# Attention's row sums inverted by a logarithm, an exponential and one refining step instead of two reciprocals

### What does this kernel compute?

```python
scores = jnp.einsum('btqhd,btkhd->bthqk', qh, kh) / math.sqrt(dh)
scores = scores + key_bias[None, :, None, None, :]
attn = jax.nn.softmax(scores, axis=-1)
out = jnp.einsum('bthqk,btkhd->btqhd', attn, vh).reshape(B, T, L, c)
out = out @ w_out.T + b_out
```

### What was edited?

The two reciprocals of 128x128 in slots 11 and 12 go. In slot 11 ScalarE takes the logarithm of the 128x256 row sums into recip and then the exponential of its negative, ahead of that slot's probabilities. In slot 12 VectorE multiplies row sums and first inverse into product, then makes (product - 2) x inverse, which is the refined inverse with its sign turned. The division in slot 13 multiplies by -1 as well.

```diff
-INVERT_AT, DIVIDE_AT, PROJECT_AT, Y_AT, Y_STATISTICS_AT = (11, 12), 13, 15, 16, 17
+LOGARITHM_AT, INVERT_AT, DIVIDE_AT, PROJECT_AT, Y_AT, Y_STATISTICS_AT = 11, 12, 13, 15, 16, 17
...
+        product = sb(attention, "product", [128, L])
...
             for s in range(FIRST_SLOT, LAST_SLOT):
                 i, r = divmod(s, 8)
+                p = query_at(s, LOGARITHM_AT)
+                if p is not None and not last_query(p):
+
+                    act.wait_ge(s_d, PRODUCTS0[p + 1])
+                    at_least(act, s_n, p)
+                    nc.scalar.activation(recip[:, :], ps_o[p % 2][:, L:2 * L], ACT.Ln).then_inc(s_lg, 1)
+                    act.wait_ge(s_lg, p + 1)
+                    nc.scalar.activation(recip[:, :], recip[:, :], ACT.Exp, scale=-1.0).then_inc(s_rg, 1)
                 if s in COPY_SLOT and COPY_SLOT[s] >= EARLY:
                     copy_values(COPY_SLOT[s])
...
-                for half in range(2):
-                    p = query_at(s, INVERT_AT[half])
-                    if p is not None and not last_query(p):
-                        lo = L // 2 * half
-                        if half == 0:
-                            dve.wait_ge(s_d, PRODUCTS0[p + 1])
-                            at_least(dve, s_n, p)
-                        vec.reciprocal(recip[:, lo:lo + L // 2], ps_o[p % 2][:, L + lo:L + lo + L // 2]
-                                       ).then_inc(s_rc, 1)
+                p = query_at(s, INVERT_AT)
+                if p is not None and not last_query(p):
+
+                    dve.wait_ge(s_rg, p + 1)
+                    vec.tensor_tensor(product[:, :], ps_o[p % 2][:, L:2 * L], recip[:, :], ALU.mult).then_inc(s_rc, 1)
+                    dve.wait_ge(s_rc, 2 * p + 1)
+                    vec.scalar_tensor_tensor(recip[:, :], product[:, :], 2.0, recip[:, :],
+                                             ALU.subtract, ALU.mult).then_inc(s_rc, 1)
                 add_tiles(dve, VECTOR, s)
...
-                    vec.tensor_tensor(attn[:, p % 2, :], ps_o[p % 2][:, 0:L], recip[:, :], ALU.mult).then_inc(s_n, 1)
+                    vec.scalar_tensor_tensor(attn[:, p % 2, :], ps_o[p % 2][:, 0:L], -1.0, recip[:, :],
+                                             ALU.mult, ALU.mult).then_inc(s_n, 1)
```

More of the change, by code:

```diff
@@ L403, in build @@
         s_d = sem("row_sums_made")
+        s_lg = sem("logarithms_of_row_sums_made")
+        s_rg = sem("first_inverses_made")
         s_rc = sem("row_sums_inverted")
```

### Where does the old version spend its time?

One profiled execution on the slowest core, in us unless ns is written; L12 is line 12 of the kernel. 1 busy time (PEld: TensorE's weight loads), 2 busy tenths in 40 slices (PEclk: granted clock), 3 DMA queues, 4 the chain that ended last, 5 costly groups with the idle time before them and its releaser, 6 DMA issues.

```text
span 389.3 us, 13020 instructions; the slowest of 8 cores (387.6 to 389.3 us)
## 1 busy us (share of the span) xinstructions
PE 372.9 (96%) x5480; PEld 306.9 (79%) x5480; DVE 311.6 (80%) x869; ACT 153.5 (39%) x325; POOL 185.2 (48%) x165
## 2 busy tenths in 40 slices
PE   8996999999999999999999888999999989999997
PEld 4564877777777787777777545999999989999996
DVE  3899878989988888988989986777777767777775
ACT  1793376666666775666456666200000000000000
POOL 8500076995999999699694000122111101114442
PEclk9999699999999999999999999999999999999999
DMA  7469648433413303312100005000000000000111
GB/s 184 155 145 218 180 124 255 104 123 111 136 35 106 97 26 100 107 45 69 43 1 2 3 3 182 3 4 2 4 4 3 2 4 3 3 4 12 54 53 68
DMA packets 14341, 27.04 MB, mean 69 GB/s; under 512 B 1690, under 2 KB 10090, under 8 KB 14154
## 3 DMA queue, kind: packets, MB, share of 16 engines
q1 hardware_dynamic: 14246, 26.19, 23.7%
q10 hardware_dynamic: 36, 0.02, 0.0%
HBM read 16.78 MB, written 9.31 MB: 67 GB/s over the span
## 4 chain that ended last, share of the span: by engine, by line
PE 82%; DVE 10%; DMA 3%; ACT 3%; issue 2%; SPq 0%; DVEq 0%
PE ps_t L1259 14%; PE ps_m L1259 12%; PE ps_o L1259 11%; PE ps_o L1181 11%; PE ps_m L1049 7%; PE ps_m L1037 6%; PE ps_t L1049 5%; PE ps_t L1037 4%; DVE row_max L829 3%; PE ps_o L1076 3%; PE ps_o L1083 2%; PE ps_k L1112 2%; DMA kstack<-parts_of_k_and_q 2%; DMA parts_of_k_and_q<-parts 1%; PE ps_o L1197 1%
## 5 line engine op out<-in xcount | busy, mean ns | idle before, releaser
L829 DVE TENSOR_REDUCE row_max<-ps_m 128x1 f32<-128x512 f32 (+1 forms) x133 | 81.4, 637 | 12.6 <-PE ps_m L1037 11.9
L544 POOL TENSOR_TENSOR sums<-sums,probs 128x1024 f32<-128x1024 f32 x36 | 85.7, 2380 | 5.2
L738 ACT ACTIVATE probs<-ps_m 128x512 f32<-128x512 f32 x116 | 66.7, 599 | 38.1 <-PE ps_m L1049 37.7
L544 POOL TENSOR_TENSOR sums<-probs 128x1024 f32<-128x1024 f32 x22 | 52.3, 2378 | 50.3 <-ACT probs L738 50.2
L641 POOL COPY state<-before 128x104 f32<-128x104 f32 x44 | 12.1, 274 | 121.9 <-DVE before L996 121.9
L1037 PE MATMUL ps_m<-kstack,qstack 96*128 96x256 f32 x245 | 53.4, 302 | 1.0 <-DMA kstack<-parts_of_k_and_q 0.9
L738 ACT ACTIVATE probs<-ps_t 128x512 f32<-128x512 f32 x76 | 45.2, 599 | 20.1 <-PE ps_t L1049 19.9
L829 DVE TENSOR_REDUCE row_max<-ps_t 128x1 f32<-128x512 f32 (+1 forms) x75 | 47.6, 637 | 6.2 <-PE ps_t L1037 6.0
L1181 PE MATMUL ps_o<-probs,v 128*32 128x256 f32 x768 | 51.8, 385 | 0.2 <-DVE y_all L923 0.2
L1049 PE MATMUL ps_m<-qstack,kstack 98*128 98x256 f32 x232 | 51.6, 310 | 0.1
L1259 PE MATMUL ps_o<-before,w_pairs 128*64 128x91 f32 x960 | 47.7, 241 | 0.0
(11 more groups left out here) (144 smaller groups left out, 564.3 us busy)
## 6 DMA issues: line engine op xcount, KB each, us to landing
parts_of_k_and_q<-parts SPq DMA_DIRECT2D x29, 256.0 KB, 3.1
kstack<-parts_of_k_and_q SPq DMA_DIRECT2D x17, 256.0 KB, 3.5
qstack<-parts_of_k_and_q SPq DMA_DIRECT2D x12, 256.0 KB, 3.5
kstack<-parts_of_k_and_q SPq DMA_DIRECT2D x17, 128.0 KB, 3.5
x_all<-x_dram SPq DMA_DIRECT2D x4, 512.0 KB, 8.4
w_later<-sweep_dram SPq DMA_DIRECT2D x1, 1728.0 KB, 8.0
qstack<-parts_of_k_and_q SPq DMA_DIRECT2D x12, 128.0 KB, 2.9
out_dram<-out_cols SPq DMA_DIRECT2D x3, 416.0 KB, 2.4
```

The costliest lines, as they stand in the source:

```text
L544: engine.tensor_tensor(sums[:, place, :], first, probs[:, tile % P_RING, :], ALU.add).then_inc(s_add[adder], 1)
L738: nc.scalar.activation(probs[:, n % P_RING, 512 * half:512 * half + 512], bank_of(SCORES_BANK[2 * n + half])[:, :], ACT.Exp, scale=SCALE). ...
L829: vec.tensor_reduce(row_max[:, p % 2, w, half:half + 1], bank_of(ROWS_BANK[m])[:, 0:n * L], AX.X, ALU.max).then_inc(s_mr, 1)
```

### What were the times without the change?

| | |
|---|---|
| time, median of 3 (lowest to highest) | 391.13 us (390.95 to 392.08) |
| the profiled execution: its time, its span | 391.1 us, 389.3 us |
| TensorE busy (matmul) | 372.9 us, 96% |
| VectorE busy | 311.6 us, 80% |
| ScalarE busy | 153.5 us, 39% |
| GpSimd busy | 185.2 us, 48% |
| chain that ended last: TensorE, VectorE, ScalarE | 82%, 10%, 3% |

### What was predicted before the run?

TensorE was taken to bound about nine queries, VectorE's chain two late ones. Savings of 1.7 us there and 0.3 us at the stage's end, less 0.6 us for late exponentials, gave -1.4 us: 389.7 us, range 387.9 to 391.6.

### Faster or slower?

Change in run time: +1.3%.

The changed kernel takes 396.42 us (median; 396.32 to 396.61), the kernel before beside it 391.09 us. The ratio is 1.0132, with a 95% interval of 1.0119 to 1.0146: 5.3 us slower.

A forecast was written before the change was run, and what follows sets the result against it.

The forecast's parts named there:

- The refining step would take about 476 ns: On VectorE, one added fused operation for each of twelve queries, priced at about the 476 ns of the one making y.
- VectorE would give back 0.85 us a query: On VectorE, in each of twelve queries: reciprocals of 1.90 us go, added work comes, about 0.85 us is given back.
- Two small terms: On VectorE, per query: the division's fused form about 60 ns more, the wait between two dependent steps about 0.1 us.
- ScalarE's logarithm and exponential would mostly fit its idle time and cost 0.6 us at the stage's end: On ScalarE: 0.77 us a query, mostly in its gap waiting for scores; late exponentials add 0.6 us at the stage's end.
- Nine queries are bound by TensorE and gain nothing; the gain lies at the late ones: Attention stage: about nine queries return nothing, two on VectorE's chain save 1.7 us, the stage's end 0.3 us from VectorE.
- The strongest way to a loss: Twelve queries: probabilities some 0.3 us beyond their slack, TensorE stalls 3.6 us, less 1.7 us gives 393.0 us; slower had 0.13.

### Why was the prediction wrong?

The forecast was 389.7 us, within 387.9 to 391.6 us; measured were 396.42 us, 5.3 us over the kernel before (ratio 1.0132, 1.0119 to 1.0146). The main cause is that the refining step on VectorE, (product - 2) x inverse, reads two tiles in SBUF, and such an instruction stands until the addition that GpSimd has in progress has ended. With the product kept in PSUM instead, nothing else altered, the kernel took 388.76 us: the wait costs 7.7 us by the medians, 7.0 us by the two ratios to the kernel before.

- **The refining step would take about 476 ns, as the fused operation that makes y.** This is the step that failed. The y operation, like the division, reads at most two large tiles of which one lies in PSUM. The refining step has both in SBUF. It took 0.42 us in four queries and 1.74 to 2.60 us in eight, 18.4 us together instead of 5.1, and each of those eight ended 0.28 or 0.29 us after an addition of GpSimd. GpSimd is busy 18.79 of 20 us around 130 us in the profile before, so meeting an addition was the likely case, not the exception. The size and type of the operands were matched with the rows, the memory in which they lie was not.
- **VectorE would give back 0.85 us a query.** It gave back nothing: its busy time went from 311.6 to 314.9 us. With the product in PSUM it falls to 303.3 us, 8.3 us for twelve queries or 0.7 us a query, near the forecast. Two small terms had no cost here: the fused form of the division takes 412 ns where the plain one took 415, not 60 ns more, and between product and refining step VectorE is idle 0.03 us, where 0.1 us was put in.
- **ScalarE's logarithm and exponential would mostly fit its idle time and cost 0.6 us at the stage's end.** Their durations were 383 and 417 ns, against 384 assumed for each. Added alone to the kernel before they cost about 0.6 us in all (ratio 1.0015, 1.0005 to 1.0024). The size is that of the forecast, the place is not: in that run's trace some 0.5 us of it lies between the divisions of the first and the ninth query (117.32 us against 116.85 on one core), where the forecast had put nothing, and none from there to the twelfth (39.65 us against 39.66). That the two sizes agree is luck.
- **Nine queries are bound by TensorE and gain nothing; the gain lies at the late ones.** The run with the product in PSUM bears this out. On one core (core 6), from the division of the first query to that of the ninth, the kernel before takes 116.85 us (69.58 to 186.43) and that run 116.99 us (70.62 to 187.61). From there to the twelfth division it is 39.66 us (to 226.09) against 37.86 us (to 225.47), 1.80 us less; the other seven cores show the same within 0.05 us. The whole gain is 2.1 us (388.76 against 390.89; 1.8 us by the ratio of 0.9954), where the forecast had 1.4.
- **The strongest way to a loss was that ScalarE's extra work would make the probabilities late, 393.0 us.** The side was right and the road was not. TensorE did come to wait, but for banks of scores that VectorE's row maxima empty. Between first and last of the twelve divisions on core 6 the changed kernel takes 163.10 us (70.07 to 233.17), the kernel before 156.51 us, the run with the product in PSUM 154.85 us. Of the 13.3 us that VectorE stands, some 7 to 7.7 us reach the end. A part of that comes by a detour: after TensorE had stood for 1.31 us at 205 us, its granted clock was 0.50 for some 3.5 us on two of the eight cores, core 6 among them, which adds 1.6 us to these two and some 0.4 us to the slowest core of that execution.
- **Rivals that the runs excluded.** Both reciprocals of before put in one slot cost nothing (390.45 us, ratio 0.9995), so it isn't the place of VectorE's work that costs. Leaving the product and the refining step out, with ScalarE's part whole, gives 388.69 us.

The rule behind the main cause is in the Trainium skill, "SBUF — State Buffer", section "Who interferes with whom": an instruction of VectorE with two SBUF inputs contends with one of GpSimd that reads SBUF. By that rule the refining step had to be priced, beside a GpSimd that is almost always adding, with the rest of an addition of 2.38 us, and the trace agrees: 1.3 to 2.2 us were added in eight of twelve.

### What carries over to other kernels?

Price an instruction of VectorE by a row that has its operands in the same memories, not only the same shape: where GpSimd works through SBUF without pause, a VectorE instruction with two SBUF inputs can cost the rest of whatever GpSimd has begun. Where one operand comes out of another VectorE instruction anyway, leaving it in the PSUM bank it came from can be the whole remedy; here that one edit turns 5.3 us of loss into 2.1 us of gain. A rise in an engine's busy time after a change that took work from it is the sign to look for: such a wait is booked as busy, not as idle, so look at the spread of durations within a group and set the ends beside the other engine's.

### What did the runs show of the hardware?

The wait goes both ways. Where the refining step began just as GpSimd moved from one addition to the next, it took 0.43 us and the addition was the one that lengthened, to 2.66 us from 2.38 (the pair of additions at 171.18 us takes 5.20 us instead of 4.90 in the same way):

```profile
68.09 2.66 POOL L547 TENSOR_TENSOR sums<-sums,probs 128x1024 f32<-128x1024 f32 x1
```

"SBUF — State Buffer" of the Trainium skill, in the same section, says that the order of issue decides who blocks; this pair, beside the eight others, agrees.

An addition that comes right behind a refining step that had waited is lengthened as well: seven of those eight took 2.45 to 2.56 us, and the eighth, which began 0.18 us later because it waited for ScalarE, 2.38 us. With the product in PSUM the additions of the same form, sums<-probs, all take 2.37 to 2.39 us.

In the changed kernel TensorE's granted clock fell on two of the eight cores (3 and 6) after the wait at 205 us. On the profiled core, 6, TensorE was idle for 1.31 us before the matmul at 205.91 us; by the microsecond (PE's busy time is the first number behind the stretch's length, the clock the first of the last three):

```profile
205.00:206.00 1.00, 0.09 (x1) 0.10 (x1) 1.00 (x3) 0.01 (x1) 1.00 (x1) 1.00 0.00 0
206.00:207.00 1.00, 1.00 (x8) 0.75 (x12) 1.00 (x3) 0.55 (x1) 1.00 (x1) 0.65 0.00 0
207.00:208.00 1.00, 1.00 (x12) 0.39 (x8) 0.98 (x2) 0.05 (x1) 0.86 (x2) 0.50 0.00 0
208.00:209.00 1.00, 1.00 (x16) 0.39 (x8) 0.00 (x0) 0.00 (x0) 1.00 (x1) 0.50 0.00 0
209.00:210.00 1.00, 1.00 (x11) 0.51 (x4) 0.00 (x0) 0.00 (x0) 0.96 (x1) 0.64 0.00 0
```

TensorE then ran at 0.50, its level of 1.2 GHz, until about 209.7 us. On core 7 it stood as long and kept 1.00:

```profile
205.00:206.00 1.00, 0.55 (x5) 0.34 (x3) 1.00 (x1) 0.96 (x2) 1.00 (x2) 1.00 0.03 8
206.00:207.00 1.00, 0.14 (x1) 0.14 (x2) 1.00 (x3) 0.00 (x0) 1.00 (x1) 1.00 0.00 0
207.00:208.00 1.00, 1.00 (x14) 0.69 (x18) 1.00 (x3) 0.60 (x1) 1.00 (x1) 1.00 0.00 0
```

What the lower clock costs is seen from the division of the ninth query to that of the twelfth: 40.60 and 40.57 us on cores 6 and 3, 38.99 to 39.03 us on the other six, so 1.6 us. It isn't the main cause of the loss: the slowest core that kept its clock has a span of 394.2 us, against 394.6 of core 6. In the three other executions of the changed kernel the slowest core was each time one with a mean clock of 0.986 or 0.987, 0.4, 1.0 and 1.4 us above the slowest core at 0.990 or more. So of the 7 to 7.7 us some 0.4 to 1.4 us may come by the clock. With the product in PSUM TensorE kept 1.00 on all eight cores from 200 to 215 us, and the same stretch takes 37.86 to 37.90 us.
